# A Mamba block with a mixture of experts: operands of the expert choice in PSUM, a later power, four PSUM banks for the first front, another order in the tail

### What does this kernel compute?

```python
def mamba_block(x, ...):                     # once forward, once on the flipped sequence
    xi, z = jnp.split(x @ in_W.T, 2, axis=-1)            # 512 channels each
    xc = jax.nn.silu(causal_conv4(xi) + conv_b)
    x_dbl = xc @ xproj_W.T
    dt = jax.nn.softplus(x_dbl[..., :16] @ dt_W.T + dt_b)
    Bm, Cm = x_dbl[..., 16:32], x_dbl[..., 32:]
    # per step t:  h = exp(dt*A)*h + (dt*x)[...,None]*B ;  y = sum_n h*C      (16 states per channel)
    return ((y + xc * Dp) * jax.nn.silu(z)) @ out_W.T
x = layernorm(x + concat(y_fwd, flip(y_bwd)) @ proj_W.T + proj_b)
logits = x @ routing_W.T + expert_bias                   # 8 experts
top_vals, top_idx = top_k(sqrt(softplus(logits)), 2)
routed = sum_e combine[e] * (silu(x @ rW1[e] + rb1[e]) @ rW2[e] + rb2[e])
x = layernorm(x + silu(x @ sW1 + sb1) @ sW2 + sb2 + routed)
```

### What does the change do?

The four comparisons of 64 elements, from SBUF to SBUF, become two of 128 elements that read one operand from the bank `mb`, where the biased logits now stay (`lg`), with a copy (`lc`) in SBUF as the other; `same` lies in that bank as well. TensorE's first expert product therefore waits for `q4`. `lg` moves from step 22 to 24, the last choice from 40 to 42, the power `p1` from 33 to 35, the hidden tiles h4 to h8 behind the Softplus `sp`; z1 to z3, w0 and the gate's SiLU move too. In the first front alone four banks take turns, and loads are waited for only where used; the weights of the next front are loaded ahead of three of the dtx stores. In the tail `start` of round 1 comes after `mix` of round 0, and `sp` ahead of h4.

```diff
 PE_SLOTS = table(
-    (-5, "x0"), (-2, "c0"), (1, "x1"), (3, "c1"), (6, "x2"), (9, "c2"), (12, "x3"), (15, "c3"), (19, "z0"),
-    (22, "xp"), (26, "dt0"), (28, "dt1"), (30, "dt2"), (32, "dt3"), (34, "z1"), (37, "w0"), (40, "z2"), (42, "w1"),
-    (45, "z3"), (47, "w2"), (50, "w3"))
+    (-5, "x0"), (-2, "c0"), (2, "x1"), (4, "c1"), (6, "x2"), (9, "c2"), (12, "x3"), (15, "c3"), (19, "z0"),
+    (22, "xp"), (26, "dt0"), (28, "dt1"), (30, "dt2"), (32, "dt3"), (34, "w0"), (40, "z1"), (42, "w1"), (45, "z2"),
+    (47, "w2"), (50, "z3"), (52, "w3"))
+ORDER = [name for slot in sorted(PE_SLOTS) for name in PE_SLOTS[slot]]
-PROJ_ACT = {13: 0, 17: 1, 20: 2, 23: 3}
+PROJ_ACT = {13: 0, 17: 1, 20: 2, 22: 3}
 ACT_SLOTS = table(
...
-    (25, "Z0"), (28, "XP"), (31, "D0"), (33, "D1"), (35, "D2"), (37, "D3"), (38, "SP"), (40, "Z1"), (45, "Z2"),
-    (50, "Z3"), (53, "SZ"))
-DVE_SLOTS = table((39, "dx0"), (44, "dx1"), (49, "dx2"), (52, "dx3"))
+    (25, "Z0"), (28, "XP"), (31, "D0"), (33, "D1"), (35, "D2"), (37, "D3"), (38, "SP"), (45, "Z1"), (50, "Z2"),
+    (55, "Z3"), (58, "SZ"))
+DVE_SLOTS = table((39, "dx0"), (44, "dx1"), (49, "dx2"), (55, "dx3"))
-MOE_PE = table((20, "tr"), (21, "lg"), *[(s, f"up{g}") for g, s in enumerate((25, 27, 30, 33, 36))], (41, "ct"),
-               *[(s, f"cb{g}") for g, s in enumerate((43, 46, 48, 50))],
-               *[(s, f"dn{k}") for k, s in enumerate((52, 53, 55, 56, 57))])
-MOE_ACT = table((20, "n0"), (20, "n1"), (24, "xt"), (30, "h0"), (30, "h1"), (32, "h2"), (32, "h3"), (35, "h4"), (35, "h5"),
-                (37, "h6"), (37, "h7"), (38, "sp"), (41, "h8"), (45, "ct"), (45, "SH"),
+MOE_PE = table((20, "tr"), (21, "lg"), *[(s, f"up{g}") for g, s in enumerate((25, 27, 30, 37, 40))], (43, "ct"),
+               *[(s, f"cb{g}") for g, s in enumerate((44, 47, 49, 51))],
+               *[(s, f"dn{k}") for k, s in enumerate((53, 54, 55, 57, 58))])
+MOE_ACT = table((20, "n0"), (20, "n1"), (24, "xt"), (30, "h0"), (30, "h1"), (32, "h2"), (32, "h3"), (38, "sp"),
+                (39, "h4"), (39, "h5"), (42, "h6"), (42, "h7"), (45, "h8"), (46, "SH"), (47, "ct"),
                 (STEPS + 13, "n2"), (STEPS + 13, "n3"))
-MOE_DVE = table((14, "b0"), (14, "b1"), (14, "v0"), (14, "v1"), (22, "lg"), (23, "q1"),
-                (23, "q2"), (24, "q3"), (24, "q4"), (25, "q5"), (26, "q6"), (27, "q7"), (40, "q8"),
-                *[(s, f"m{g}") for g, s in enumerate((45, 47, 49, 51))], (59, "s2"),
+MOE_DVE = table((14, "b0"), (14, "b1"), (14, "v0"), (14, "v1"), (24, "lg"), (24, "lc"), (24, "q1"),
+                (24, "q2"), (25, "q3"), (25, "q4"), (25, "q5"), (42, "q6"),
+                *[(s, f"m{g}") for g, s in enumerate((46, 48, 50, 52))], (60, "s2"),
                 (60, "b2"), (60, "b3"), (61, "v2"), (61, "v3"))
-... (11, "k1"), (33, "p1"),
+... (11, "k1"), (35, "p1"),
-TAIL = ((0, "start"), (0, "up"), (1, "start"), (0, "mix"), (0, "down"), (1, "up"), (0, "end"),
+TAIL = ((0, "start"), (0, "up"), (0, "mix"), (1, "start"), (0, "down"), (1, "up"), (0, "end"),
 TAIL_ACT = {"start": (("n0", "n1"), ("xt",)),
-            "up": (("h0", "h1"), ("h2", "h3"), ("h4", "h5"), ("h6", "h7"), ("sp",), ("h8",)),
-            "mix": (("ct",), ("SH",)), "down": (), "end": (("n2", "n3"),)}
+            "up": (("h0", "h1"), ("h2", "h3"), ("sp",), ("h4", "h5"), ("h6", "h7"), ("h8",)),
+            "mix": (("SH",), ("ct",)), "down": (), "end": (("n2", "n3"),)}
+        def front_bank(win, name):
+            return (fb, u_vec, mb, y)[ORDER.index(name) % 4] if win.j is None else fb
...
             sp.dma_start(x_t[:, :, :], a["x_t"][0]).then_inc(s_xload, 16)
+            sp.dma_start(conv_b[:, :, :], a["conv_b"]).then_inc(s_conv_b, 16)
             sp.dma_start(fw[:, :], a["fw"][0]).then_inc(s_fw, 16)
-            sp.dma_start(conv_b[:, :, :], a["conv_b"]).then_inc(s_w, 16)
...
-            for i in range(NT):
+            keep_dtx(w0, 0)
+            load_spread(w0, 0, 1)
+            load_front(w0)
+            for i in range(1, NT):
                 keep_dtx(w0, i)
-                if i == 0:
-                    load_spread(w0, 0, 1)
             for q in range(4):
                 load_c(w0, q)
-            load_front(w0)
...
                     keep_dt(win)
+                    keep_dtx(win, 0)
                 if experts:
                     load_w2(win)
                 if not win.last:
-                    keep_dtx(win, 0)
                     keep_dtx(win, 1)
                     load_spread(win, 0, 1)
+                    keep_dtx(win, 2)
                     load_front(win)
-                    keep_dtx(win, 2)
                     keep_dtx(win, 3)
...
+                elif kind in "lq":
+                    in_ps = ex.mb[:, 0:2 * NEXP].rearrange("p (t e) -> p t e", t=2)
+                    other = in_ps.unsqueeze(2).broadcast_to([P, 2, NEXP, NEXP])
+                    own = ex.logit[:, :, :].unsqueeze(3).broadcast_to([P, 2, NEXP, NEXP])
+                    pairs = 2 * NEXP * NEXP
+                    same = ex.mb[:, pairs:2 * pairs]
+                    if name == "lg":
+                        op = nc.vector.tensor_tensor(in_ps, in_ps, router_b[:, :, :], ALU.add)
+                    elif name == "lc":
+                        op = nc.vector.tensor_copy(ex.logit[:, :, :], in_ps)
+                    elif name == "q1":
+                        op = nc.vector.tensor_tensor(ex.cmp_gt[:, :, :, :], other, own, ALU.is_gt)
+                    elif name == "q2":
+                        op = nc.vector.tensor_tensor(same.rearrange(...), other, own, ALU.is_equal)
+                    elif name == "q3":
+                        op = nc.vector.tensor_tensor(same, same, before[:, :], ALU.mult)
+                    elif name == "q4":
+                        op = nc.vector.tensor_tensor(gt, gt, same, ALU.add)
+                    elif name == "q5":
+                        op = nc.vector.tensor_reduce(ex.rank[:, :, :], ex.cmp_gt[:, :, :, :], AX.X, ALU.add)
+                    else:        # q6, the last choice: as q8 before
...
-                        other = ex.logit[:, t, :].unsqueeze(1).broadcast_to([P, NEXP, NEXP])
-                        own = ex.logit[:, t, :].unsqueeze(2).broadcast_to([P, NEXP, NEXP])
-                        out, cmp = (ex.cmp_gt, ALU.is_gt) if k in "13" else (ex.cmp_eq, ALU.is_equal)
-                        op = stt(out[:, t, :, :], other, 1.0, own, ALU.mult, cmp)
...
                     if g == 0:
-                        pe.wait_ge(ex.m_dve, win.unit(ex.m_dve, MDVE_AT["lg"]))
+                        pe.wait_ge(ex.m_dve, win.unit(ex.m_dve, MDVE_AT["q4"]))
```

More of the change, by code:

```diff
@@ L72 @@
     (3, "hs0"), (3, "hl2"), (7, "hs1"), (7, "hl3"), (11, "hs2"), (15, "hs3"), (19, "hl0"), (23, "hl1"))
[L74 to L78 removed]
+MOE_PE = table((20, "tr"), (21, "lg"), *[(s, f"up{g}") for g, s in enumerate((25, 27, 30, 37, 40))], (43, "ct"),
[3 more added lines that the diff above has]
+                (39, "h4"), (39, "h5"), (42, "h6"), (42, "h7"), (45, "h8"), (46, "SH"), (47, "ct"),
                 (STEPS + 13, "n2"), (STEPS + 13, "n3"))
[L80 to L82 removed]
+MOE_DVE = table((14, "b0"), (14, "b1"), (14, "v0"), (14, "v1"), (24, "lg"), (24, "lc"), (24, "q1"),
+                (24, "q2"), (25, "q3"), (25, "q4"), (25, "q5"), (42, "q6"),
+                *[(s, f"m{g}") for g, s in enumerate((46, 48, 50, 52))], (60, "s2"),
                 (60, "b2"), (60, "b3"), (61, "v2"), (61, "v3"))
[L84 removed]
+MOE_POOL = table((3, "a1"), (7, "a2"), (11, "g1"), (11, "e1"), (11, "r1"), (11, "k1"), (35, "p1"),
                  *[(STEPS + 3, x) for x in ("g2", "e2", "r2", "k2")])
 ROUNDS = ((1, 2), (0, 3))
[L90 removed]
+TAIL = ((0, "start"), (0, "up"), (0, "mix"), (1, "start"), (0, "down"), (1, "up"), (0, "end"),
         (1, "mix"), (1, "down"), (1, "end"))
@@ L95 @@
 TAIL_ACT = {"start": (("n0", "n1"), ("xt",)),
-            "up": (("h0", "h1"), ("h2", "h3"), ("h4", "h5"), ("h6", "h7"), ("sp",), ("h8",)),
-            "mix": (("ct",), ("SH",)), "down": (), "end": (("n2", "n3"),)}
-TAIL_DVE = {"start": (("b0", "b1", "v0", "v1"),), "up": (("lg",), ("q1", "q2", "q3", "q4", "q5", "q6", "q7"), ("q8",)),
+            "up": (("h0", "h1"), ("h2", "h3"), ("sp",), ("h4", "h5"), ("h6", "h7"), ("h8",)),
+            "mix": (("SH",), ("ct",)), "down": (), "end": (("n2", "n3"),)}
+TAIL_DVE = {"start": (("b0", "b1", "v0", "v1"),), "up": (("lg", "lc", "q1", "q2", "q3", "q4", "q5"), ("q6",)),
             "mix": (("m0",), ("m1",), ("m2",), ("m3",)), "down": (("s2",),), "end": (("b2", "b3", "v2", "v3"),)}
@@ L245, in build @@
         s_passed = sem("s_passed")
-        s_w, s_w2, s_w3, s_wt = sem("s_w"), sem("s_w2"), sem("s_w3"), sem("s_wt")
+        s_conv_b, s_w, s_w2, s_w3, s_wt = sem("s_conv_b"), sem("s_w"), sem("s_w2"), sem("s_w3"), sem("s_wt")
         s_set_pe, s_set_act, s_set_dve, s_set_pool = (sem(f"s_set_{e}") for e in ("pe", "act", "dve", "pool"))
@@ L546, in front @@
                     act.wait_ge(s_crow, win.at(s_crow, 16, -1))
```

(92 more changed lines are left out.)

### What does the profiler show before the change?

The page is one execution under the profiler, slowest core; times in us unless marked ns, Lnnn a source line. Parts: engine busy times, 40 slices in busy tenths (PEclk is TensorE's granted clock), DMA queues, the critical chain, the costliest instruction groups (busy, mean ns, idle before and its releaser), DMA issues. The chain is left out here.

```text
span 4600.4 us, 40673 instructions
## 1 busy us (share of the span) xinstructions
PE 3612.9 (79%) x11794; PEld 1600.4 (35%) x11794; DVE 3694.0 (80%) x4104; ACT 2805.7 (61%) x4643; POOL 3803.7 (83%) x1645
## 2 busy tenths in 40 slices
PE   6777777777888878788878788788788887876787
PEld 2222222223333333333333333333333333333565
DVE  0999989998888888888888888888888888889421
ACT  2666666666666666666666666666666666665422
POOL 0999999998888888888888888888888888888511
PEclk8888888888888888888888888888888888887777
DMA  3333333343333443333443343443334344334200
GB/s 142 117 138 138 138 138 138 138 155 135 126 143 143 147 146 142 120 149 144 152 149 130 130 150 128 157 147 144 140 123 145 141 147 148 141 120 159 68 0 19
DMA packets 169429, 606.35 MB, mean 132 GB/s; under 512 B 16732, under 2 KB 66918, under 8 KB 121591
## 3 DMA queue, kind: packets, MB, share of 16 engines
q1 hardware_dynamic: 169206, 603.77, 35.9%
HBM read 508.81 MB, written 94.90 MB: 131 GB/s over the span
## 5 line engine op out<-in xcount | busy, mean ns | idle before, releaser
L769 POOL TENSOR_TENSOR p<-h,c_rows 128x2048 f32<-128x2048 f32 x512 | 2318.2, 4528 | 360.2 <-DVE h L919 360.0
L919 DVE TENSOR_TENSOR_SCAN h<-da_vec,state,u_vec 128x512 f32<-128x512 f32 x1024 | 1310.4, 1280 | 163.6 <-POOL p L769 46.8
L919 DVE TENSOR_TENSOR_SCAN h<-da_pool,state,u_pool 128x512 f32<-128x512 f32 x1024 | 1255.3, 1261 | 0.0
L758 POOL TENSOR_TENSOR u_pool<-spread,b_rows 128x1024 f32<-128x1024 f32 x512 | 1207.2, 2358 | 35.3 <-DMA spread<-dtx_d 35.3
L640 ACT ACTIVATE da_vec<-spread,a_neg 128x512 f32<-128x512 f32 x1024 | 728.4, 715 | 260.7 <-DVE h L919 260.3
L900 DVE TENSOR_TENSOR u_vec<-b_ps,spread 128x512 f32<-128x512 f32 x1024 | 706.9, 690 | 177.8 <-ACT b_ps L588 164.6
L1015 PE MATMUL fb<-x_t,fw 128*128 128x512 f32 x1024 | 619.8, 737 | 252.6 <-DVE dt L826 111.5
L640 ACT ACTIVATE da_pool<-spread,a_neg 128x512 f32<-128x512 f32 x1024 | 696.2, 680 | 1.4
L1106 PE MATMUL y<-p,fold 128*32 128x512 f32 x4112 | 628.1, 687 | 84.9 <-POOL p L769 84.8
L580 ACT ACTIVATE state<-h,carry 128x4 f32<-128x4 f32 x512 | 152.5, 298 | 759.8 <-DVE h L919 759.3
L1006 PE MATMUL fb<-xi,fw 128*128 128x512 f32 x1024 | 498.9, 632 | 112.4 <-ACT xi L558 112.4
(11 more groups left out here) (261 smaller groups left out, 3611.2 us busy)
## 6 DMA issues: line engine op xcount, KB each, us to landing
spread<-dt_d SPq DMA_DIRECT2D x128, 1024.0 KB, 5.1
spread<-dtx_d SPq DMA_DIRECT2D x128, 1024.0 KB, 7.0
fw<-in_fw SPq DMA_DIRECT2D x33, 2048.0 KB, 12.3
wbuf<-in_w SPq DMA_DIRECT2D x49, 1152.0 KB, 7.5
b_rows<-bc SPq DMA_DIRECT2D x32, 1024.0 KB, 5.0
dt_d<-dt SPq DMA_DIRECT2D x32, 1024.0 KB, 5.0
dtx_d<-dt SPq DMA_DIRECT2D x128, 256.0 KB, 2.5
c_rows<-bc SPq DMA_DIRECT2D x128, 256.0 KB, 4.5
```

Source lines behind the costliest of these rows:

```text
L758: nc.gpsimd.tensor_tensor(u_pool[:, at:at + 2, :], dtx_s[:, i % 2, 2:4, :], b_rows[:, e, q:q + 1, :].broadcast_to([P, 2, T]), ALU.mult).th ...
L769: nc.gpsimd.tensor_tensor(p[:, to:to + 4, :], h[:, at:at + 4, :], c_rows[:, q:q + 1, :].broadcast_to([P, 4, T]), ALU.mult).then_inc(s_mul, 1)
L919: nc.vector.tensor_tensor_scan(h[:, s % RING, :], da, u, state[:, win.d, s:s + 1], ALU.mult, ALU.add).then_inc(s_scan, 1)
```

### How fast was the old version?

| what | value |
|---|---|
| time, median of 3 runs | 4602.94 us (4595.94 to 4607.99) |
| profiled execution, its own time | 4602.28 us |
| its span in the profile | 4600.4 us |
| busy: PE, DVE, ACT, POOL | 79%, 80%, 61%, 83% of the span |
| first matmul on PE | 20.15 us |
| first window's first operation on DVE | 101.7 us |
| last scan product on POOL begins | 4301.08 us |
| mean granted TensorE clock | 0.832 of full |

### What was expected?

In windows with experts neither GpSimd nor VectorE is full; they stop each other. From 4603 us it took 180 for these windows, 17 for setup and 10 for the tail, giving 4396, leaned back to 4400; range 4340 to 4480.

### Faster or slower?

The kernel now needs 4.5% less time.

The changed kernel takes 4393.74 us (median of four runs, 4390.45 to 4395.36), against 4601.81 us for the kernel before, timed on the same chip: a ratio of 0.9547, 95% interval 0.953 to 0.9563. It is 208 us faster. The profiled execution took 4393.64 us, with a span of 4391.8 us; the mean granted clock of TensorE rose from 0.832 to 0.858 of full.

The account below looks back on a forecast made before the run.

Parts of the forecast that it names:

- a forecast of 180: 24 windows with expert work: 7.5 us net gained in each, 180 us in all.
- 4.78 us for this stall: Expert choice: GpSimd idled 4.78 us for scans after a 4.84 us comparison pair; a PSUM operand should remove nearly all 4.5.
- the later power: Router's power on GpSimd: the 4.25 us idle wait before it should vanish one group later.
- the 9.0 us a window: Windows with experts: at most 4.78 + 4.25 = 9.0 us a window gained on the path.
- the 2.79 us before the logits: Windows with experts: taking the logits two steps later removes part of the 2.79 us wait before them.
- The net of 7.5 us a window: Windows with experts: 7.5 us left of at most 9.0 after the last choice and later z and SiLU work give some back.
- half of GpSimd's 18 us of idle time a window: Windows with experts: of GpSimd's some 18 us of idle time a window, about half stays.
- The warning about the last choice: Last choice: two SBUF operands, still blockable by GpSimd, gives some gain back; in the slower case a denser GpSimd blocks it.
- Setup, 15 to 20 us: Setup: an earlier TensorE start and four banks, ending waits on ScalarE for one bank, should bring 15 to 20 us.
- The eight windows without experts: The eight windows without experts: claimed to gain nothing.
- Tail, 10 us: Tail: Softplus before the last hidden tiles lets a round's four powers run beside the up products, about 10 us.
- The rival for slower: 32 windows: late front weights delay TensorE ahead of x0, last choice blocked; 4 us more each, about 4730 us; chance 0.03.

Follow-up runs that it names:

- the one-line undoing: The changed kernel with only the two comparisons of the expert choice reading both operands from SBUF again, first expert product still waiting for `q4`: 4561.6 us (0.9915).
- the clean one: The changed kernel with the old seven-operation choice in SBUF at the new steps, first expert product waiting for `lg` alone: 4516.44 us (0.9809).

### Why the prediction came out right, and where its reasons were wrong

The forecast was 4400 us, range 4340 to 4480; measured were 4393.7 us. The total was right, and so was the place. The sum behind it was not: one of its two terms was worth nothing, a term that was missing stood in for it, and luck made the two meet. Some four fifths of the gain lie in the 24 windows with experts, 161.3 us in the 23 that can be cut out and 4.4 us in the last, against a forecast of 180.

**The main cause.** VectorE's comparisons of the logits, with both operands in SBUF, stood still while GpSimd worked; one operand in PSUM ended that. Their busy time fell from 135.7 to 14.0 us. The kernel before holds a control. Beside a busy GpSimd 63 of its 96 comparisons took 0.41 to 2.56 us, and each of these ended 0.08 us after an instruction of GpSimd; the other 33 took some 0.2 us. In the tail, where GpSimd stood idle, all 32 took 0.22 us, from the same kind of operands:

```profile
L866 DVE SCALAR_TENSOR_TENSOR u_pool<-u_pool 128x64 f32<-128x64 f32 x32 | 5.0, 218 | 0.0
```

With the old operations put back, and everything else of the change kept, the kernel took 4516.4 us against 4603.8 before on the same chip. So the rest of the change (order of the steps, setup, tail) brought 87 us without the new choice, and the new form of the choice the other 121 of the 208 us. Put alone into the kernel before it was worth 65 us. Of the 7.0 us a window, that is 5.2 us in the new order and 3.1 us in the old one; the forecast had 4.78 us for this stall, before it took back a part.

By this rule of the Trainium skill (SBUF — State Buffer, Who interferes with whom and the summary of rules) a VectorE instruction with two SBUF inputs contends with a GpSimd instruction that reads SBUF, and the one that comes second is fully blocked. The trace agrees: put back to two SBUF inputs, the comparisons of 128 elements took 3.74 and 2.43 us in one window, each to the end of one GpSimd instruction, and 0.29 us with one input in PSUM.

**The step that failed: the later power.** The prediction counted the 4.25 us that GpSimd waited for ScalarE's Softplus as time on the path, because the next product's scans had ended, and gave 4.25 of the 9.0 us a window that it put on the path to it. It is worth nothing. With the power at its old step, and all else of the change, the kernel took 4393.25 us; in the old order, with the new choice, moving it changed 4533.7 to 4537.5 us, whose spreads overlap. GpSimd's idle time stayed the same in both pairs: 10.7 us a window in the new order, 14.6 us in the old one. What it no longer lost before the power it lost behind it: in two windows of the old order 10.9 us for the Softplus went and 8.2 us more for VectorE's scans came. That a wait has useful work behind it doesn't put it on the path; GpSimd has to be the engine that limits further on, and there, as the traces read, VectorE was, itself waiting for ScalarE and TensorE.

**A term that was missing: the order of the steps.** The prediction had it only as something that gives a little back, apart from part of the 2.79 us before the logits. It brought 1.8 us a window with the old choice and 3.9 us with the new one. Two windows before, and after, show VectorE's waits for the copy to b_ps at 11.9 and 6.3 us, for the bank of the logits at 4.4 and none, for the sum y at 4.5 and 0.3 us. Its halves don't add: with the experts' steps old the window took 132.4 us, with the front's steps old 133.0, with both old 133.5, with both new 129.6. The net of 7.5 us a window that was forecast met the 7.0 us measured by luck: this missing term stood in for the power. The forecast had also left half of GpSimd's 18 us of idle time a window; 10.7 of 17.6 us were left.

**The warning about the last choice** was right as an observation: on a denser GpSimd it grew from 25.5 to 62.3 us. As a price it was wrong. With its product moved to GpSimd, VectorE was busy 40.6 us less and the kernel took 4392.8 us, the same. The 4 us more a window for the slower case came in nowhere.

**Setup, 15 to 20 us.** The first matmul of TensorE came 7.2 us earlier (20.15 to 12.93 us), the first operation of the first window 16.2 us, as forecast, but the first product on VectorE 23.8 us (113.88 to 90.12 us). The term that was not counted is the reload of the front's weights, issued at 97.09 us before and at 72.24 us after. Before, TensorE waited 5.5 us for it ahead of x0, and ScalarE's copy of x0 stands ahead of the one to b_ps; after, TensorE did not wait for it there. ScalarE before and after:

```profile
112.11 0.58 ACT L558 COPY xi<-fb 128x512 f32<-128x512 f32 x1 [7.84 <-PE fb L1015]
```

```profile
88.34 0.59 ACT L564 COPY xi<-fb 128x512 f32<-128x512 f32 x1 [1.70 <-PE fb L1035]
```

No run separated this from the four banks and the earlier start; it is read from the two traces. The eight windows without experts were forecast at zero, and gained 12.4 us, of which 9.3 in the first. Most of these 9.3 are this same wait: from the window's first operation to its first product it was 12.2 us before and 4.6 after.

**Tail, 10 us.** It gained 14.3 us. The first round's four powers began 51.0 us after the start of GpSimd's last product of the loop, and 62.3 us before the change. One run put back, besides the experts' steps of the windows, ScalarE's order in the rounds (Softplus behind h6 and h7, copy ahead of the SiLU), and kept the new order of the rounds. Its tail took 294.0 us in place of 285.1: this part, which the forecast sized at about 10 us, is worth 8.9. The other 5 us were left out of the forecast; `start` of round 1 behind `mix` of round 0 is what is left for them, and was not run alone.

**The rival for slower,** TensorE waiting for the front's weights ahead of x0, came true in part: in the changed kernel it waited for them once in each of eight windows without experts, 22.9 us in all, and in none with experts. Total, times and longest:

```profile
PE fb L1035 <- DMA fw<-in_fw: 22.9, 8, 3.4
```

It didn't make these windows slower: windows 2 to 8 took 801.4 us, and 804.6 before, without such a wait.

### What carries over to other kernels?

Look for small VectorE operations whose time varies with what GpSimd does: a single operand in PSUM can be worth many times their own length. Price a removed wait by what the engine waits for next, and not by its length: the wait before the power and the stall at the last choice were both worth nothing here. Steps that are moved together have to be tried together, and an undoing has to put back the dependencies as well: the one-line undoing cost 168 us, the clean one 121 to 123 us.

### What did the runs show of the hardware?

- A blocked VectorE operation ends with an instruction of GpSimd: the held comparisons 0.08 to 0.16 us after one. As a rule it gets in between two instructions of GpSimd that follow at once. Two comparisons in a row so cost 6.17 us; four cost 6.47 us, as GpSimd stood idle for the last two.
- It does not always get in. 9 of the 24 last choices of the changed kernel were held past the end of one instruction of GpSimd and to the end of the next, for 3.06 to 4.84 us. No run tells what parts them from the 15 that were held by one instruction (1.29 to 2.33 us).
- A VectorE operation with a single SBUF operand was held as well: the comparison of 16 ranks with a constant ended 0.03 to 0.06 us after an instruction of GpSimd in all 24 windows with experts, and took 0.17 us in one window and 1.49 us in another, 0.906 us on average. In the tail, where GpSimd stood idle, it took 0.17 us each time. The sum over 128 elements right before it, also from SBUF, kept 0.29 us. No run tells what parts the two.
- TensorE's clock fell after short gaps. Granted clock in the column before the last two, in three stretches of one window of the changed kernel:

```profile
2117.00:2121.00 4.00, 4.00 (x18) 1.66 (x17) 3.86 (x5) 2.97 (x7) 4.00 (x2) 1.00 0.00 0
2124.00:2129.00 5.00, 1.68 (x11) 0.56 (x12) 4.84 (x6) 4.96 (x7) 3.69 (x2) 0.72 0.32 134
2130.00:2136.00 6.00, 5.33 (x7) 1.73 (x7) 5.17 (x6) 2.44 (x6) 5.30 (x3) 0.50 0.22 64
```

In the middle stretch the granted clock went from 1.00 to 0.50, at 2126.2, and TensorE then ran at 1.2 in place of 2.4 GHz: the four products of a z tile took 3.78 us, and 1.98 us shortly before at full clock. Ahead of the fall TensorE had stood idle for 2.58 us, for the last choice on VectorE:

```profile
2124.64 0.39 PE L1089 MATMUL mb<-ident,small 128*9 128x128 f32 x2 [2.58 <-DVE small L891]
```

The gap of 2.68 us for ScalarE's copy began at 2126.0, 0.2 us before the fall, and the copy itself at 2128.29, behind it. Over the whole kernel the last choice cost no clock: taken off VectorE, it left the mean granted clock at 0.858.
